# A two-layer gated attention and expert block: the routing of a group spread over more steps, and the zero pads written in wider packets

### Which function is being tuned?

```python
x = x + tanh(g_xattn[0]) * L0_xattn(layernorm(x), ctx, ctx, ...)
x = x + tanh(g_ffn[0])   * L0_ffn(layernorm(x), ...)      # top 2 of 8 experts
x = x + tanh(g_xattn[1]) * L1_xattn(layernorm(x), ctx, ctx, ...)
x = x + tanh(g_ffn[1])   * L1_ffn(layernorm(x), ...)

def L1_ffn(x, gate_w, gate_b, w1, b1, w2, b2):            # x: 16 x 128 x 128, 8 experts
    scores = softmax(einsum('bsd,ed->bse', x, gate_w) + gate_b)
    topk_scores, topk_idx = top_k(scores, 2)
    dispatch = einsum('bsk,bske->bse', topk_scores, one_hot(topk_idx, 8))
    out = zeros_like(x_flat)                              # 2048 rows
    for i in range(8):
        wi = w_flat[:, i:i + 1]
        h = relu(einsum('nd,hd->nh', x_flat * wi, w1[i]) + b1[i])
        y = einsum('nh,dh->nd', h, w2[i]) + b2[i]
        out = where(wi > 0, y, out)                       # the later of the two experts stays
    return out
```

### What was edited?

On TensorE, the transposes of a group's rows move to the end of its step 2 (b % 4 = 2), its logits to step 3 and its ranks to step 1 of the next four. ScalarE makes the rows two by two in steps 1 and 2, and weighs them two by two in steps 1 and 2 of the next four. VectorE takes the top logit in step 3 and makes all picks in step 0 of the next four, before that step's statistics; the rest of the routing follows in step 1. The scatters begin a step later. Each pad of 128 zero rows is written as 32 packets of four rows, from a tile of 32 partitions, and the eight zero tiles at the end of the slots likewise, in eight transfers instead of one.

```diff
@@ first attention, sync and gpsimd
-            sp.dma_start(k.slots[1][E * REGION:].rearrange('t s c -> s t c'), rows(k.zero_row[:, :], E)).then_inc(k.zeros_in_slots, 16)
+            for tile in range(E * REGION, E * REGION + E):
+                sp.dma_start(k.slots[1][tile].rearrange('(p r) c -> p (r c)', p=32), k.zero_rows[:, :]).then_inc(k.zeros_in_slots, 16)
@@ put_pad
-            queue.dma_start(slots_dram.rearrange("t s c -> (t s) c")[bass.ds(at, 128), :], k.zero_row[:, :]).then_inc(pads_set, 16)
+            pad = slots_dram.rearrange("t s c -> (t s) c")[bass.ds(at, 128), :].rearrange("(p r) c -> p (r c)", p=32)
+            queue.dma_start(pad, k.zero_rows[:, :]).then_inc(pads_set, 16)
@@ tensor, project_out
-                if b >= GB + 1 and (b - GB - 1) % GB == 0:
-                    pe.wait_ge(lg_ready, (b - GB - 1) // GB + 1)
-                if b >= 2 * GB - 1 and (b - 2 * GB + 1) % GB == 0 and b < B - 1:
-                    pe.wait_ge(rank_ready, (b - 2 * GB + 1) // GB + 1)
+                if b >= GB + 2 and (b - GB - 2) % GB == 0:
+                    pe.wait_ge(lg_ready, (b - GB - 2) // GB + 1)
+                if b >= 2 * GB and b % GB == 0:
+                    pe.wait_ge(rank_ready, (b - 2 * GB) // GB + 1)
@@ tensor, turn_rows and ranks
-                    pe.wait_ge(x_ready, GB * g + GB + 1)
+                    pe.wait_ge(x_ready, GB * g + GB + 2)
...
-                    pe.wait_ge(x_ready, GB * g + 2 * GB - 1)
+                    pe.wait_ge(x_ready, GB * g + 2 * GB)
@@ tensor, step
                 if b:
                     values(b - 1, 1)
-                if b % GB == 2 and g >= 0:
-                    turn_rows(g)
+                if stage == 3 and g >= 0:
+                    logits(g)
+                if stage == 1 and g >= 1:
+                    ranks(g - 1)
                 if b + 2 < B:
                     turn_x(b + 2)
                 if b + 1 < B:
                     scores(b + 1, 1)
                 turn_probs(b, 1)
-                if b % GB == 2 and g >= 0:
-                    logits(g)
-                if b % GB == 0 and g >= 1:
-                    ranks(g - 1)
...
                 if b + 2 < B:
                     project_q(b + 2, 1)
+                if stage == 2 and g >= 0:
+                    turn_rows(g)
                 values(b, 0)
@@ scalar, step
-                if stage == 2 and g >= 0:
-                    take_rows(g)
+                if stage == 3 and g >= 0:
+                    take_logits(g)
+                if stage == 1 and g >= 1:
+                    take_ranks(g - 1)
                 if ahead:
                     take_xnT(b + 2)
                 take_pT(b, 1)
-                if stage == 2 and g >= 0:
-                    exponentials(b + 1, 0)
-                    take_logits(g)
-                if stage == 0 and g >= 1:
-                    exponentials(b + 1, 0)
-                    take_ranks(g - 1)
+                if b == B - 1:
+                    route_exponentials(g)
                 if ahead:
                     take_q(b + 2, 0)
-                if following and (stage % 2 or g < 0 or (stage == 0 and g == 0)):
+                if following:
                     exponentials(b + 1, 0)
+                if stage == 2 and g >= 0:
+                    for s in range(2, GB):
+                        row(GB * g + s)
                 take_pT(b, 2)
...
-                if stage == 0 and g >= 1:
-                    for s in range(GB):
+                if stage == 1 and g >= 0:
+                    for s in range(2):
+                        row(GB * g + s)
+                if stage == 1 and g >= 1:
+                    for s in range(2):
                         weigh(GB * (g - 1) + s)
-                if stage == 1 and g >= 0:
-                    for s in range(GB):
-                        row(GB * g + s)
                 if stage == 2 and g >= 0:
+                    take_rows(g)
+                if stage == 2 and g >= 1:
+                    for s in range(2, GB):
+                        weigh(GB * (g - 1) + s)
+                if stage == 3 and g >= 0:
                     tails(g)
-                    route_exponentials(g)
+                    if following:
+                        route_exponentials(g)
@@ gpsimd, step and after the steps
-                    if g == 1 and stage and r >= 1:
-                        scatter(GB * (r - 1) + stage - 1)
-                    if g == 1 and stage == 0 and r >= 2:
-                        scatter(GB * (r - 2) + GB - 1)
+                    if g == 1 and stage >= 2 and r >= 1:
+                        scatter(GB * (r - 1) + stage - 2)
+                    if g == 1 and stage < 2 and r >= 2:
+                        scatter(GB * (r - 2) + stage + 2)
...
-            scatter(B - 2 * GB - 1)
             deviations(2 * GROUPS - 1)
-            for b in range(B - 2 * GB, B):
+            for b in range(B - 2 * GB - 2, B):
                 scatter(b)
@@ vector, route_between: the picks from sums_and_first_key to second_pick, of
@@ group g in stage 3 before, of group g - 1 in stage 0 after; chosen_probs to
@@ one_rank, of group g - 1, in stage 0 before, in stage 1 after
-                if stage == 2 and g >= 0:
-                    if place == 5:
+                if stage == 3 and g >= 0 and b + 1 < B:
+                    if place == 4:
                         dve.wait_ge(lg_ready, g + 1)
                         top_logit(g, lg_sb[:, :, :])
-                    if place == 6:
+                    if place == 5:
                         shifted_logits(g, lg_sb[:, :, :])
@@ vector, step
                 if b:
                     row_stats(b - 1)
-                if stage == 3 and g >= 0 and b + 1 < B:
-                    second_pick(g)
-                    last_of_both(g)
-                    mark_uses(g)
+                if b + 1 == B:
+                    second_largest(g)
...
                 if stage == 0 and g >= 1:
+                    last_of_both(g - 1)
+                    mark_uses(g - 1)
+                if stage == 1 and g >= 1:
                     slots(g - 1)
                 if stage == 0 and g >= 0:
                     second_stats(g)
```

More of the change, by code:

```diff
@@ L423, in _ @@
                 nc.gpsimd.memset(v[q][:, :, :, :, :], 0.0).then_inc(zeros_set, 1)
-            nc.gpsimd.memset(k.zero_row[:, :], 0.0).then_inc(zero_row_set, 1)
+            nc.gpsimd.memset(k.zero_rows[:, :], 0.0).then_inc(zero_row_set, 1)
             pool.wait_ge(half_set, 1)
@@ L726, in _ @@
                 if tile == 0:
-                    sp.wait_ge(k.zeros_in_slots, 16)
+                    sp.wait_ge(k.zeros_in_slots, 16 * E)
                     sp.wait_ge(pads_set, 16 * E)
@@ L848, in step @@
             def step(b):
-                g = b // GB - 1
+                g, stage = b // GB - 1, b % GB
                 turn_probs(b, 0)
@@ L1356, in route_between @@
                     if place == 0:
+                        sums_and_first_key(g - 1)
+                    if place == 1:
+                        first_pick(g - 1)
+                    if place == 2:
+                        mark_first(g - 1)
+                    if place == 3:
+                        without_first(g - 1)
+                    if place == 4:
+                        second_largest(g - 1)
+                    if place == 5:
+                        below_second(g - 1)
+                    if place == 6:
+                        second_key(g - 1)
+                    if place == 7:
+                        second_pick(g - 1)
+                if stage == 1 and g >= 0 and place == 4:
+                    centres(GROUPS + g)
+                if stage == 1 and g >= 1:
+                    if place == 0:
                         chosen_probs(g - 1)
@@ L1368, in route_between @@
                         one_rank(g - 1, kept_rank)
-                if stage == 1 and g >= 0 and place == 4:
-                    centres(GROUPS + g)
-                if stage == 2 and g >= 0:
-                    if place == 5:
+                if stage == 3 and g >= 0 and b + 1 < B:
+                    if place == 4:
                         dve.wait_ge(lg_ready, g + 1)
                         top_logit(g, lg_sb[:, :, :])
-                    if place == 6:
+                    if place == 5:
                         shifted_logits(g, lg_sb[:, :, :])
[L1377 to L1391, removed]
             def step(b):
@@ L1403, in step @@
                 else:
-                    for place in range(2, 8):
-                        route_between(b, place)
-                    second_pick(g)
-                    last_of_both(g)
-                    mark_uses(g)
-                    chosen_probs(g)
-                    chosen_prob(g)
-                    weights(g)
+                    dve.wait_ge(lg_ready, g + 1)
+                    top_logit(g, lg_sb[:, :, :])
+                    shifted_logits(g, lg_sb[:, :, :])
+                    sums_and_first_key(g)
```

(16 more changed lines are left out.)

### What did one profiled run look like?

The page is one execution under the profiler, slowest core; times in us unless marked ns, Lnnn a source line. Parts: engine busy times, 40 slices in busy tenths (PEclk is TensorE's granted clock), DMA queues, the critical chain, the costliest instruction groups (busy, mean ns, idle before and its releaser), DMA issues. The chain is left out here.

```text
span 633.5 us, 14939 instructions
## 1 busy us (share of the span) xinstructions
PE 549.4 (87%) x4549; PEld 443.2 (70%) x4550; DVE 381.1 (60%) x1059; ACT 369.4 (58%) x1164; POOL 357.7 (56%) x363
## 2 busy tenths in 40 slices
PE   4699999995999998999987788999889888615996
PEld 2365666663758677999965677888779767515995
DVE  5577778776283001444324899988887995351664
ACT  4689999992452664443344566767566664302663
POOL 4766666663237721444535889785686775420444
PEclk9899999999899998999998699999899997856999
DMA  3011111168311784222141044342241300152331
GB/s 104 2 58 60 58 58 58 58 185 243 121 67 52 295 331 162 68 70 74 56 114 36 1 149 153 124 176 101 101 142 76 119 9 9 43 107 70 85 98 43
DMA packets 36267, 62.35 MB, mean 98 GB/s; under 512 B 7554, under 2 KB 24834, under 8 KB 32994
## 3 DMA queue, kind: packets, MB, share of 16 engines
q1 hardware_dynamic: 29266, 40.02, 21.2%
q10 hardware_dynamic: 3168, 13.31, 5.5%
q0 software_dynamic: 3776, 8.31, 4.0%
HBM read 38.63 MB, written 25.58 MB: 101 GB/s over the span
## 5 line engine op out<-in xcount | busy, mean ns | idle before, releaser
L371 ACT ACTIVATE att_probs<-att_sc_ps,att_low 128x128 f32<-128x128 f32 x256 | 90.0, 379 | 2.5 <-DVE att_low L495 2.1
L444 POOL TENSOR_TENSOR att_probs<-att_probs,att_inv 128x512 f32<-128x512 f32 x64 | 66.5, 1040 | 43.6 <-DVE att_inv L515 43.6
L1143 POOL TENSOR_TENSOR lay_probs<-lay_probs,lay_low 128x512 f32<-128x512 f32 x64 | 66.6, 1041 | 27.6 <-DVE lay_low L1235 27.1
L1148 POOL TENSOR_TENSOR lay_probs<-lay_probs,lay_inv 128x512 f32<-128x512 f32 x64 | 67.5, 1055 | 21.1 <-DVE lay_inv L1246 21.0
L242 PE MATMUL att_sc_ps<-att_kT,att_qT 128*128 128x512 f32 x128 | 72.6, 657 | 2.0 <-issue 1.2
L1846 POOL DMA_INDIRECT outs<-ffn_y,ffn_xin x39 | 37.5, 962 | 56.5 <-DVE ffn_y L1931 54.0
L1240 DVE TENSOR_REDUCE lay_total<-lay_probs 128x4 f32<-128x512 f32 x64 | 43.5, 679 | 28.8 <-ACT lay_probs L969 28.1
L981 ACT ACTIVATE lay_pT<-lay_t_ps 128x512 f32<-128x512 f32 x64 | 38.0, 594 | 33.0 <-PE lay_t_ps L790 32.9
L969 ACT ACTIVATE lay_probs<-lay_probs 128x512 f32<-128x512 f32 x64 | 40.0, 626 | 28.8 <-POOL lay_probs L1143 28.7
L1771 ACT ACTIVATE kept_kv<-ffn_bank 128x512 f32<-128x512 f32 x56 | 32.8, 597 | 40.5 <-PE ffn_bank L1651 27.2
L495 DVE TENSOR_REDUCE att_low<-att_sc_ps 128x4 f32<-128x512 f32 x64 | 44.2, 691 | 20.2 <-PE att_sc_ps L242 18.0
(11 more groups left out here) (277 smaller groups left out, 1312.6 us busy)
## 6 DMA issues: line engine op xcount, KB each, us to landing
kv<-kept_kv ACTq DMA_DIRECT2D x12, 1024.0 KB
kept_kv<-kv SPq DMA_DIRECT2D x12, 1024.0 KB, 4.9
kept_wup<-in_up SPq DMA_DIRECT2D x16, 256.0 KB, 4.6
kept_wdn<-in_down SPq DMA_DIRECT2D x16, 256.0 KB, 5.1
kept_kv<-slots SPq DMA_DIRECT2D x23, 128.5 KB, 2.1
ffn_xin<-slots SPq DMA_DIRECT2D x39, 65.0 KB
slots<-in_padding SPq DMA_DIRECT2D x8, 260.0 KB, 3.9
kept_wide_rows<-outs SPq DMA_DIRECT2D x8, 256.0 KB, 3.9
```

Source lines behind the costliest of these rows:

```text
L371: last = nc.scalar.activation(p[:, hh, :], src[:, hh, :], ACT.Exp, bias=low[U * q + g][:, hh:hh + 1], scale=-1.0, accum_out=total[U * q + ...
L444: nc.gpsimd.tensor_tensor(p, p, wide(inv[U * q + g][:, :], S), ALU.mult).then_inc(probs_ready, 1)
L1143: nc.gpsimd.tensor_tensor(p, p, wide(low[U * (b % 2) + g][:, :], S), ALU.subtract).then_inc(shifted, 1)
L1148: nc.gpsimd.tensor_tensor(p, p, wide(inv[U * (b % 2) + g][:, :], S), ALU.mult).then_inc(probs_ready, 1)
```

### How fast was the old version?

| | before |
|---|---|
| time, median of 3 (range) | 632.37 us (629.71 to 632.53) |
| profiled execution, its span | 635.32 us, 633.5 us |
| TensorE busy | 549.4 us (87%) |
| VectorE busy | 381.1 us (60%) |
| ScalarE busy | 369.4 us (58%) |
| GpSimd busy | 357.7 us (56%) |
| chain that ended last, by engine | PE 23%, DVE 10%, POOL 6%, issue 4%, ACT 4%, DMA 1% |
| queue q10 over the span | 3,168 packets, 13.31 MB, 5.5% of 16 engines |

### Did it help?

Run time went up by 1.4%.

| | before | after |
|---|---|---|
| median (range), 15 runs each | 632.27 us (627.92 to 636.43) | 642.59 us (634.12 to 645.55) |
| ratio to before, 95% interval | | 1.0141 (1.0111 to 1.0171) |
| profiled execution, its span | 635.32 us, 633.5 us | 642.94 us, 641.1 us |
| TensorE / VectorE busy | 549.4 / 381.1 us | 556.6 / 381.2 us |
| ScalarE / GpSimd busy | 369.4 / 357.7 us | 369.9 / 358.2 us |

A forecast was written before the change was run, and what follows sets the result against it. The prediction took TensorE to set the pace around the change. From 632.4 us it subtracted 5.5 us of routing losses and 2.5 us for the pads, giving 624.4 us, with a range of 616 to 631.

The forecast's parts named there:

- about 1 us each: On TensorE, new waits of the ranks early in step 9 and of the transposes close behind the batch before: about 1 us each.
- 1.7 us behind the first wait for ranks: On TensorE, a granted clock of 0.86 after the first wait for ranks was said to cost about 1.7 us more.
- The way to lose that the prediction named: VectorE, busy 12.3 of 12.9 us before the first ranks' wait, becomes the limit as picks and statistics share one step.
- 5.5 us from rows and ranks out of the way: In the attention steps, 5.5 of the 9 us lost to routing beyond its work were expected to go.
- The 9 us that it was taken from: In TensorE's stretches between output projections, routing was said to lose about 9 us beyond its real work.
- Its price for VectorE as the limit: VectorE as limit: 3 us more in each of three groups, less the pads' gain, giving 638 us.
- 2.5 us gained: At the routing's end, fewer, larger pad packets free the DMA engines for the last scatters: 2.5 us counted.

### Why was the prediction wrong?

The forecast was 624.4 us, faster; the kernel took 642.6 us, slower by 1.41%.

1. **Main cause: the transposes' new place.** The prediction gave the two new waits, of the transposes and of the ranks, "about 1 us each". Before, the transposes of a group's rows stood ahead of their step's output projection; now they stand soon behind it, and VectorE must first read its result from the same bank, behind masks, minima and sums of the next batch. They waited 1.57, 1.57 and 3.41 us, and in TensorE's order everything behind them waited too. With that one call moved further back, behind the values and the last turned probabilities, the kernel took 631.99 us (ratio 0.9974): 10.6 of the changed kernel's us hang on it.

2. **The step that failed most: a wait was priced by its own length.** The prediction charged the clock to a wait that would go, 1.7 us behind the first wait for ranks, and none to the waits that would come. Behind the longest of them the granted clock fell to 0.71 of full speed over the stretch from one projection to the next, that is, part of it ran at the lower of the two levels, 1.2 GHz instead of 2.4. With the three waits kept but filled with transposes that nothing uses, the kernel took 636.39 us, 7.1 us less, and that stretch stood at 1.00. (In the kernel before, the stretch from the same projection stood at 0.73 without these waits and took 10.99 us, so that low clock is not all new.) The runs agree: of the changed kernel's 15, the eleven at a mean clock of 0.932 or less took 642.0 to 645.6 us, the four at 0.936 or more 634.1 to 639.1. The clock made the larger part of the loss, the waiting itself the smaller. The Trainium skill (TensorE: Matmul & The Clock Gate, What's actually happening) says that the gate is set by "how busy the PE has been recently"; the third stretch agrees, with 1.00 behind the filled wait and 0.71 behind the bare one. The two waits of 1.57 us are not shown to have cost any clock: the stretches that hold them stood at 0.90, but the slow matmuls there came behind the logits, and with the transposes moved further back and no wait left, a stretch still stood at 0.89.

3. **The ranks.** Their wait for the uses was put at about 1 us too, and was 2.0 and 3.4. But with the ranks alone moved behind their step's turned probabilities the kernel took 639.23 us (ratio 1.0133, against 1.0141; four runs). The wait for the uses fell from 5.4 to 1.4 us and the one for the turned probabilities rose from 1.5 to 5.5, because VectorE, busy for 13.08 of the 13.18 us there, had become the limit of that stretch. The way to lose that the prediction named, VectorE's picks and statistics in one step, is real there, but it is not what made the kernel slower: with ranks and transposes both moved back and VectorE's work left as it was, the kernel took 629.82 us (ratio 0.9940).

4. **The gain was there.** The prediction expected 5.5 us from rows and ranks out of the way. The change with both calls moved back, against the kernel before with the pads alone: 0.9940 and 1.0054 make 1.1%, some 7 us (5.6 by the medians, 629.82 and 635.41). The size was about right; which of the moves gave it was not tested one by one. The 9 us that it was taken from do not follow from the rows it names: waits of 4.1 and 1.6 us and 1.7 us of clock make 7.4, and after the second wait for ranks the clock stood at 1.00. Its price for VectorE as the limit adds up to 638.9 us, not 638.

5. **The pads.** The prediction counted 2.5 us gained. The last scatter did land in 5.26 us instead of 7.33, which is about the size forecast. But the prediction passed over the eight zero tiles written during the first attention, now in eight transfers: SyncE took 4.75 us to issue them instead of 0.58, the loads behind them were issued 2.5 us later, and TensorE waits for those. The pads alone made the kernel slower (ratio 1.0054); with the zero tiles in one transfer they made it faster (0.9955). The Trainium skill (DMA: Bandwidth & Descriptors, Issuing engines are not separate DMA queues) calls the sequencer's time to initiate a DMA usually small beside the DMA itself. For each transfer alone the trace agrees, with a median of 0.48 us to issue and 4.8 to land. The eight issues still add up to 4.75 us on a queue whose later loads TensorE needed.

Put end to end, the ratios make the whole 1.41%: 1.14% gained, and lost 0.54% by the pads with their eight transfers, 1.67% by the place of the transposes and 0.34% by that of the ranks, the last not clear of noise. The range missed because the only loss it held was VectorE's: the waits were put too short, and the clock behind them and the eight transfers at nothing.

### What carries over to other kernels?

When an instruction moves to another place in an engine's order, read from the trace when its last input is ready and compare that with the new place; what it has to wait, everything behind it waits. A move to a later place can bring a new wait too, when it carries the instruction behind a producer that it now depends on. On TensorE, price a new wait with the clock behind it, and by several runs: the same 16 matmuls took 1.16 us at the full clock and 1.83 right behind a wait of 2.00 us. When one transfer becomes eight, look at what is issued behind them on the same queue and who waits for the last of it.

### What did the hardware show?

The clock behind the same wait differed between executions. In the changed kernel the stretch with the wait of 3.41 us took 17.41 us at a granted clock of 0.71; with the ranks alone moved, the same stretch with the same wait took 15.09 us at 0.89. Run by run the clock goes with the time: the changed kernel's runs lie between 634 and 646 us at mean clocks of 0.947 to 0.926, the ten with the transposes moved back between 630 and 634 at 0.947 to 0.936.

The clock also fell without a wait. Five of the kernels have the logits, 16 matmuls of eight columns in a row, just ahead of scores that do not wait. In their traces the 16 scores behind them took between 1.32 and 2.08 us in seven of ten cases, and 1.16 in the other three, whether the transposes' wait ahead was bare, filled or gone. In the kernel before, where other matmuls follow the logits, the clock stood at 1.00 in both such stretches. Why is not shown.

A small operation on VectorE with two inputs can take as long as a large one on GpSimd. In the changed kernel the combination of both picks, 128x4 elements, took 0.96 us in the two groups inside the steps and 0.16 us in the two after them. The first ran from 456.19 to 457.15 us, when GpSimd multiplied 128x512 elements from 456.09 to 457.13; in the kernel before all four took 0.16. The Trainium skill (GPSIMD Engine Reference, Specifications) lists GpSimd's access to SBUF as shared with VectorE, in contention with its instructions that read two inputs there; these rows agree. It stood directly ahead of the uses that TensorE was waiting for.
